# Loading the step registers of a merge block in four groups of eight between the matmuls

### What is the reference?

```python
h = jnp.maximum(_layernorm(x, axis=-1), 0.0)
x = x + _L1_gnn_ref(h, edge_weight1, L1_gnn_weight, edge_type_8, src, dst)   # relation messages
...
x = x + _L2_gnn_ref(h, edge_index, edge_attr_32, ...)                        # two attention convolutions
...
x = x + _L3_gnn_ref(h, edge_index, L3_gnn_W1, L3_gnn_b1, L3_gnn_W2, L3_gnn_b2)  # two graph convolutions
# in each:
out = jax.ops.segment_sum(msg, dst, num_segments=n)
```

### Which lines change?

The table `steps` gets another layout, so that the columns and the slots of four steps lie side by side, eight values in a row. Ahead of the block loop the registers of block 0 are loaded in four groups of eight. In a block, after each four steps the group that they used is loaded for the next block. The matmuls, their order and their waits stay as they are. (`PARTS` of the setup is only renamed to `banks`.)

```diff
--- before.py
+++ after.py
@@ -43,6 +43,7 @@
 HUGE = 3.0e38
 S = 16
 STAIRS = 74 * S
+PARTS = 4
 SLOT = 128
 BLOCKS = STAIRS // S
 QUARTERS = 4
@@ -231,7 +232,7 @@
         g.across = keep("across", [P, P])
         g.steep = keep("steep", [P, STAIRS])
         g.src_rows = keep("src_rows", [P, T], i32)
-        g.steps = keep("steps", [P, 3 * S], i32)
+        g.steps = keep("steps", [P, 2, PARTS, 2, S // PARTS], i32)
         g.blocks = keep("blocks", [P, 6], i32)
         setw(g, "gcn2", keep("w_gcn2", [P, 4 * D]))
         for name in ("bg1", "bg2"):
@@ -323,7 +324,7 @@
 
 
     w = g.w
-    PARTS = ((0, 512), (512, 1024), (1024, STAIRS))
+    banks = ((0, 512), (512, 1024), (1024, STAIRS))
     with Room(nc, g, "setup") as r:
         src_i, dst_i, next_i, later_i, type_i, some_i = (r.sb(n, [P, WIDE], i32) for n in ("src_i", "dst_i", "next_i", "later_i", "type_i", "some_i"))
         src, norm, etype, jump, src_row, dst_row, high, follow = (r.sb(n, [P, WIDE]) for n in (
@@ -464,9 +465,9 @@
                 link(v.tensor_tensor(moved[:, :], edge[:, 0:1], before[:, 0:1], ALU.subtract))
                 link(v.tensor_scalar(moved[:, :], moved[:, :], -float(D), float(S * D), ALU.mult, ALU.add))
                 link(v.tensor_scalar(at[:, :], node[:, :], node[:, 0:1], None, ALU.subtract))
-                v.tensor_scalar(g.steps[:, 0:S], edge[:, :], float(MID), None, ALU.mult)
-                v.tensor_scalar(g.steps[:, S:2 * S], at[:, :], float(SLOT), None, ALU.mult)
-                v.tensor_scalar(g.steps[:, 2 * S:3 * S], edge[:, :], float(D), None, ALU.mult)
+                for k, wide in enumerate((MID, D)):
+                    v.tensor_scalar(g.steps[:, k, :, 0, :], grouped(edge[:, :], S // PARTS), float(wide), None, ALU.mult)
+                    v.tensor_scalar(g.steps[:, k, :, 1, :], grouped(at[:, :], S // PARTS), float(SLOT), None, ALU.mult)
                 v.tensor_scalar(g.blocks[:, 0:1], node[:, 0:1], float(MID), None, ALU.mult)
                 link(v.tensor_scalar(ended[:, :], node[:, 0:1], float(S), 0.0, ALU.subtract, ALU.max))
                 v.tensor_copy(g.blocks[:, 2:3], ended[:, :])
@@ -481,12 +482,12 @@
             @block.tensor
             def _(pe):
                 pe.wait_ge(passed, QUARTERS)
-                for lo, hi in PARTS:
+                for lo, hi in banks:
                     nc.tensor.matmul(ps_steep[:, lo:hi], g.dst_wide[0:1, 0:P], ones_row[:, lo:hi], start=True, stop=False)
                     for q in range(QUARTERS):
                         nc.tensor.matmul(ps_steep[:, lo:hi], jump[0:RUNS, q * P:(q + 1) * P], past[q][0:RUNS, lo:hi],
                                          start=False, stop=(q == QUARTERS - 1))
-                for lo, hi in PARTS:
+                for lo, hi in banks:
                     for q in range(QUARTERS):
                         done = nc.tensor.matmul(ps_path[:, lo:hi], g.ones[0:RUNS, :], past[q][0:RUNS, lo:hi],
                                                 start=(q == 0), stop=(q == QUARTERS - 1))
@@ -969,6 +970,21 @@
 
 
 
+class Steps:
+
+
+    def __init__(self, nc, pe, g, name, kind, wide):
+        self.nc, self.pe, self.g, self.name, self.kind, self.wide = nc, pe, g, name, kind, wide
+
+    def load(self, m, part):
+
+        n = S // PARTS
+        regs = [self.nc.tensor.alloc_register(f"{self.name}_step{m}_{part}_{k}") for k in range(2 * n)]
+        self.nc.tensor.load(regs, self.g.steps[m:m + 1, self.kind, part, :, :].rearrange("p x n -> p (x n)"))
+        return ([self.pe.snap(x, donate=True, min_val=0, max_val=(T - 1) * self.wide) for x in regs[0:n]],
+                [self.pe.snap(x, donate=True, min_val=0, max_val=(S - 1) * SLOT) for x in regs[n:2 * n]])
+
+
 def merge_rows(nc, g, name, msgs, base, to, alpha=None):
 
 
@@ -1016,12 +1032,10 @@
             @block.tensor
             def _(pe):
                 pe.wait_ge(blanked, 1)
+                steps = Steps(nc, pe, g, name, 1, D)
+                parts = [steps.load(0, part) for part in range(PARTS)]
                 for m in range(BLOCKS):
                     k = m % 2
-                    regs = [nc.tensor.alloc_register(f"{name}_step{m}_{n}") for n in range(2 * S)]
-                    nc.tensor.load(regs, g.steps[m:m + 1, S:3 * S])
-                    slot = [pe.snap(x, donate=True, min_val=0, max_val=(S - 1) * SLOT) for x in regs[0:S]]
-                    of = [pe.snap(x, donate=True, min_val=0, max_val=(T - 1) * D) for x in regs[S:2 * S]]
                     if m >= 2:
                         pe.wait_ge(added, m - 1)
                     for h in range(S * SLOT // 512):
@@ -1029,11 +1043,17 @@
                     if alpha is not None and (m == 0 or ready_by(m) > ready_by(m - 1)):
                         pe.wait_ge(scaled, ready_by(m))
                     pe.wait_ge(hot_made, m + 1)
-                    for n in range(S):
-                        done = nc.tensor.matmul(ps[k][:, bass.ds(slot[n], SLOT)], hot[k][:, n, :],
-                                                each_group(msgs[:, bass.ds(of[n], D)], SLOT // D),
-                                                start=False, stop=(n == S - 1), skip_group_check=True)
-                    done.then_inc(summed, 1)
+                    for part in range(PARTS):
+                        of, slot = parts[part]
+                        for i in range(S // PARTS):
+                            n = part * (S // PARTS) + i
+                            done = nc.tensor.matmul(ps[k][:, bass.ds(slot[i], SLOT)], hot[k][:, n, :],
+                                                    each_group(msgs[:, bass.ds(of[i], D)], SLOT // D),
+                                                    start=False, stop=(n == S - 1), skip_group_check=True)
+                            if n == S - 1:
+                                done.then_inc(summed, 1)
+                        if m + 1 < BLOCKS:
+                            parts[part] = steps.load(m + 1, part)
 
             @block.vector
             def _(dve):
@@ -1669,12 +1689,10 @@
             @block.tensor
             def _(pe):
                 pe.wait_ge(blanked, 1)
+                steps = Steps(nc, pe, g, name, 0, MID)
+                parts = [steps.load(0, part) for part in range(PARTS)]
                 for m in range(BLOCKS):
                     k = m % 2
-                    regs = [nc.tensor.alloc_register(f"{name}_step{m}_{n}") for n in range(2 * S)]
-                    nc.tensor.load(regs, g.steps[m:m + 1, 0:2 * S])
-                    of = [pe.snap(x, donate=True, min_val=0, max_val=(T - 1) * MID) for x in regs[0:S]]
-                    to = [pe.snap(x, donate=True, min_val=0, max_val=(S - 1) * SLOT) for x in regs[S:2 * S]]
                     pe.wait_ge(hot_made, m + 1)
                     if m >= 2:
                         pe.wait_ge(added, m - 1)
@@ -1682,11 +1700,17 @@
                         nc.tensor.matmul(ps[k][:, h * 512:(h + 1) * 512], blank[:, 0:P], blank[:, :], start=True, stop=False, skip_group_check=True)
                     need = pe.value_load(g.blocks[m:m + 1, 1:2], min_val=1, max_val=STEPS)
                     pe.wait_ge(arrived, need)
-                    for n in range(S):
-                        done = nc.tensor.matmul(ps[k][:, bass.ds(to[n], SLOT)], hot[k][:, n, :],
-                                                each_group(msgs[:, bass.ds(of[n], MID)], SLOT // MID),
-                                                start=False, stop=(n == S - 1), skip_group_check=True)
-                    done.then_inc(summed, 1)
+                    for part in range(PARTS):
+                        of, slot = parts[part]
+                        for i in range(S // PARTS):
+                            n = part * (S // PARTS) + i
+                            done = nc.tensor.matmul(ps[k][:, bass.ds(slot[i], SLOT)], hot[k][:, n, :],
+                                                    each_group(msgs[:, bass.ds(of[i], MID)], SLOT // MID),
+                                                    start=False, stop=(n == S - 1), skip_group_check=True)
+                            if n == S - 1:
+                                done.then_inc(summed, 1)
+                        if m + 1 < BLOCKS:
+                            parts[part] = steps.load(m + 1, part)
 
             @block.vector
             def _(dve):
```

### What does the profiler show before the change?

How to read it: one execution, slowest core, us unless ns; L and a number is a source line. 1 busy time by engine, 2 the same in 40 slices (tenths; PEclk the granted TensorE clock), 3 DMA queues, 4 the chain that set the end, 5 groups by cost and what they waited for, 6 DMA issues and landing times. The chain is left out here.

```text
span 9683.4 us, 92868 instructions
## 1 busy us (share of the span) xinstructions
PE 5020.6 (52%) x28330; PEld 3919.5 (40%) x28330; DVE 5117.3 (53%) x6982; ACT 781.7 (8%) x1232; POOL 4346.4 (45%) x3738
## 2 busy tenths in 40 slices
PE   4553333320666784444468445555687611841387
PEld 2442111110222474444357345555577511740275
DVE  6995333335888764556576222222768600840157
ACT  0231000000000000112110000000003200000001
POOL 0588888870444104667620355554000276037404
PEclk9756666665555697667779776667899855975599
DMA  1473222228000253222236322222458600120007
GB/s 58 125 213 99 19 19 19 19 26 313 15 15 15 78 193 100 70 66 74 65 101 193 104 83 82 82 81 82 144 194 299 248 16 15 48 85 13 8 1 212
DMA packets 664206, 894.14 MB, mean 92 GB/s; under 512 B 437555, under 2 KB 450249, under 8 KB 662800
## 3 DMA queue, kind: packets, MB, share of 16 engines
q1 hardware_dynamic: 316112, 483.95, 16.3%
q10 hardware_dynamic: 191040, 303.84, 8.9%
q0 software_dynamic: 156800, 102.99, 7.2%
HBM read 492.49 MB, written 404.27 MB: 93 GB/s over the span
## 5 line engine op out<-in xcount | busy, mean ns | idle before, releaser
L803 POOL DMA_INDIRECT gc_msgs<-t,src_rows x784 | 785.1, 1001 | 1592.6 <-POOLq L143 928.8
L1686 PE MATMUL gc_ps<-gc_msgs,gc_hot 128*128 x4736 | 654.3, 287 | 828.7 <-issue 779.8
L1686 PEld LDWEIGHTS gc_ps<-gc_msgs,gc_hot 128*128 128x128 f32 x4736 | 609.4, 202 | 900.9 <-issue 900.6
L803 POOL DMA_INDIRECT at2s_ends<-h,src_rows x392 | 374.8, 956 | 964.1 <-POOLq L143 513.5
L803 POOL DMA_INDIRECT at1s_ends<-x,src_rows x392 | 412.4, 1052 | 742.0 <-POOLq L143 483.9
L1710 DVE TENSOR_TENSOR gcn_acc<-gcn_acc,gc_ps 128x512 f32 x148 | 101.8, 688 | 1168.1 <-remote 964.5
L843 POOL DMA_INDIRECT acc<-de_summed,de_put x392 | 662.2, 1689 | 121.4 <-issue 94.9
L588 PE MATMUL de_counts<-de_hot_col,de_hot_part 128*128 128x512 bf16 (+1 forms) x784 | 254.5, 516 | 888.9 <-DVE de_hot_col L575 888.9
L1181 PE MATMUL re_psR<-w_rel,re_hT 64*128 64x512 f32 x784 | 544.4, 1119 | 282.4 <-issue 229.6
L803 POOL DMA_INDIRECT re_rows<-x,src_rows x392 | 371.4, 947 | 471.7 <-DVEq L1121 358.3
L588 PEld LDWEIGHTS de_counts<-de_hot_col,de_hot_part 128*128 128x128 bf16 x784 | 109.2, 145 | 1014.9 <-DVE de_hot_col L575 895.5
(11 more groups left out here) (437 smaller groups left out, 12207.7 us busy)
## 6 DMA issues: line engine op xcount, KB each, us to landing
rew_win<-x SPq DMA_DIRECT2D x74, 544.0 KB, 5.0
at1w_win<-g SPq DMA_DIRECT2D x74, 544.0 KB, 4.9
at2w_win<-g SPq DMA_DIRECT2D x74, 544.0 KB, 4.9
x<-rew_win ACTq DMA_DIRECT2D x74, 512.0 KB, 5.0
h<-at1w_win ACTq DMA_DIRECT2D x74, 512.0 KB, 4.7
h<-at2w_win ACTq DMA_DIRECT2D x74, 512.0 KB, 4.8
gcn_acc<-t SPq DMA_DIRECT2D x8, 3200.0 KB
t<-dd_t ACTq DMA_DIRECT2D x49, 512.0 KB, 2.6
```

The lines of the kernel that those rows point to most:

```text
L803: nc.gpsimd.indirect_dma_start(buf[:, t * width:(t + 1) * width], None, table, bass.IndirectOffsetOnAxis(ap=rows[:, t:t + 1], axis=0)).the ...
L1686: done = nc.tensor.matmul(ps[k][:, bass.ds(to[n], SLOT)], hot[k][:, n, :], each_group(msgs[:, bass.ds(of[n], MID)], SLOT // MID), start=Fa ...
```

### How fast was the old version?

| what | before |
|---|---|
| time, median of 3 (lowest to highest) | 9687.91 us (9672.98 to 9707.03) |
| the profiled execution's own time | 9685.34 us |
| its span | 9683.4 us |
| busy: TensorE matmul, weight load | 5020.6 us (52%), 3919.5 us (40%) |
| busy: VectorE, GpSimd, ScalarE | 5117.3 us (53%), 4346.4 us (45%), 781.7 us (8%) |
| mean granted TensorE clock, share of full speed | 0.722 |
| relation merge, 3290 to 3716 us: matmul, weight load, VectorE busy | 342.41, 301.67, 262.95 of 426 us |
| the same stretch: granted clock, share of the DMA engines' time | 0.99, 0.58 |

### What was expected?

It took TensorE's instruction queue, not its array, as the bound: 210 us more in the merges, 60 in the last convolution and 10 in the first sum to 280 us, giving 9965 us, 8 in 10 between 9840 and 10110.

### Faster or slower?

Change in run time: +1.6%.

With the change the kernel takes 9852.09 us (median of 8 runs, 9821.77 to 9860.94) against 9688.85 us before (8 runs, 9668.87 to 9719.82): 1.0163 times as long, 95% interval 1.0145 to 1.0181. The profiled span grew by 161.1 us, from 9683.4 to 9844.5.

What follows compares the result with a forecast made beforehand.

Steps and rivals of the forecast that it cites:

- The queue is the bound, and the array isn't.: Relation merge: 32-register load about 3.05 us plus 2.2 us of step issue nearly fill the 5.65 us period; array idles 0.91.
- Moving the load between the matmuls hides nothing.: Merges and last convolution: the load stays on TensorE's queue, in order, without slack, so moving it hides nothing.
- A load of eight costs 0.72 to 0.85 us, so four cost 0.7 to 1.2 us more than one of 32.: Last convolution: four loads of eight take 2.9 to 3.4 us against 2.13 to 2.18, 0.7 to 1.2 more per block.
- The line from one register: TensorE's queue: straight line from 1 to 32 registers, 59 ns a register, 0.72 us for eight, 2.9 for four such loads.
- The same excess in the merges, 0.95 us a block.: Merges: about 0.95 us more on each of 222 blocks, 210 us in all.
- The convolutions.: Last convolution: 60 us more over 68 issue-bound blocks; first, partly held by its gathers and VectorE, perhaps 10 us more.
- The strongest way to the other side, eight registers for 0.4 us.: In 290 merge and convolution blocks, four loads take 1.6 us, saving 0.5 each: about 9540 us; chance of faster 0.11.

### Why was the prediction right, and where its size was off?

The kernel became 1.63% slower (1.0145 to 1.0181), 163 us. The main cause is that TensorE's instruction queue sets the pace of the blocks, and the loads now stand on it longer. In the last convolution four loads of eight registers take 2.41 us per block where one of 32 took 2.18; in the three merges they take 3.59 where it took 3.10. The period of a block rose with them: by 0.38 us in the convolution's tail (5.29 to 5.68) and by 0.53 us in the merges (5.61 to 6.14). In the merges the longer load time comes from the place and not from the split: with the same four loads at the top of the block it was 3.13 us.

The forecast of 9965 us was 113 us too high, and 9852 lies near the lower end of its range. That it lies in the range at all is partly luck. With the split alone, the four loads at the top of the block, the kernel became 1.01% slower, which beside 9688.85 us is 9787 us, below the range; the prediction gave the place between the matmuls no price.

*The queue is the bound, and the array isn't.* Right. The prediction read it from the length of the load and of the sixteen steps' issue, which together nearly fill a block's period, and from the array's idle time with nothing named but issue. With the loads left out after the first block, the convolution's tail fell from 5.29 to 4.43 us per block. In the merges it holds only by a little: without loads they fell from 5.61 to 5.48, because VectorE then waits for the next window (62.8 us in a stretch of 200). Much less could have been won than the 3.1 us of load per block suggest, even by hiding them fully.

*Moving the load between the matmuls hides nothing.* Right, and shown by itself in the convolution: one load of 32 put behind the twelfth step gave 5.27 us per block, the same as at the top (5.29). In the merges the place did worse than hide nothing, as told below. The Trainium skill (Perfetto Trace Analysis, section Sequencer Loop) has instructions for the engine pushed into a queue, and control instructions carried out by the sequencer itself. The trace agrees: in the kernel before, a load of the relation merge lasts from 3504.26 to 3507.27 us; the last register arithmetic of the steps ahead of it starts at 3504.04 and the next at 3507.35, while the matmuls issued earlier run until 3506.41.

*A load of eight costs 0.72 to 0.85 us, so four cost 0.7 to 1.2 us more than one of 32.* This is the step that was mis-sized. It drew straight lines from one register (0.31 us on this queue) and from two (0.54 us on VectorE's) to 32. Measured without other traffic, eight took 0.60 us and four 0.335. From four to eight registers that is 0.067 us each, and from eight to 32 (2.18 us) 0.066, but from one to four only 0.009. The line from one register spread that nearly free start over all 31 and came out too flat and too high at eight; the two-register load of another queue doesn't lie on the curve of this one. Four loads of eight thus cost 0.23 us more than one of 32, and the convolution's block grew by some 0.16 us beside the loads (3.11 to 3.27 us of other time). Three more loads bring three more pauses: with the four loads one behind the other, 0.06 us pass between one and the next.

*The same excess in the merges, 0.95 us a block.* Too large as a sum (0.53 measured, 115 us in all in place of 210), and made of another thing for the most part. With the four loads at the top of the block the merges took 5.84 us, 0.22 more than before, with nearly the same time in loads (3.13 us); the other 0.30 us came from where the loads stand. The prediction had no term for that: it saw that loads in the merges were longer (3.05 us against 2.18) and carried the excess over all the same. It is a hold. In the changed kernel the third load of a block, issued about 1.5 us after the store of the block before, ends 3.2 to 3.5 us after that store in nine blocks of ten, and takes 1.8 us where the others take 0.6. With the four loads at the top it is the first that is held: it takes 1.35 us in the median and ends at about the same time, 3.5 us after the store. With the window transfers cut to 64 columns the third load of the changed kernel took 0.60 us and the merges 4.95 us per block, the loads between the steps as in the changed kernel. The last four steps stand behind the held load, and with them the sums and the next store. A single load of 32 in that place, behind the twelfth step, was held longer still (3.80 us, where it takes 2.18 undisturbed) and made the kernel 2.25% slower.

*The convolutions.* 60 us were forecast for the last and 10 for the first. The traces show 15 and 31 us. The blocks that the queue bounds account for some 40 us of the two: about 26 in the last, where each block grew by 0.38 us and not by 0.95, and 14 in the first. The other 6 us lie in the blocks that wait for their gathers; whether the change has a part in them isn't shown.

*The strongest way to the other side, eight registers for 0.4 us.* At 0.60 us it failed, but not by far: below 0.545 us, a quarter of 2.18, the split by itself would have shortened the loads in the convolution.

What stays open is how the transfers hold a load, and what ends the hold. With the third load moved behind the last step the second load was held in its place and the kernel was still 1.16% slower, so the loop from held load to sums to the next store was seen in the trace but not separated from the hold as such. No run placed all loads outside the first 3.5 us after a store.

### What carries over to other kernels?

A load into registers is work of the queue that issues the matmuls; placing it among them hides it only if that queue has slack, which is read by adding up the queue's own instructions over a period, as the busy share of the engine doesn't hold them. Before a load is split, measure the load in the size that it will have, on the same queue: a line through other sizes came out a fifth to two fifths too high here. And before a load is hidden, ask what comes next: here the merges had 0.14 us per block to give. Where a load shares its time with large transfers, its place decides its length: the same third load took 1.78 us with them and 0.60 without.

### What did the runs show of the hardware that was not expected?

A register load from SBUF is held in the early part of large transfers. In the merges a load of eight that was issued 1.4 to 1.8 us after a store (512 KB) and a window load (544 KB) took 1.8 us in place of 0.60, and with transfers of about a sixteenth of the size it took 0.60 at the same moment. In the same blocks the loads issued some 0.3 and 4.0 us after the store took 0.60 in the median, although such transfers need about 5 us to land. The Trainium skill (SBUF — State Buffer, section SBUF: two separate sides) says that engine ports and DMA ports of SBUF can't contend with each other. The page speaks of engine ports; which side a register load of TensorE's queue uses, no run here shows. So the measurement neither bears the rule out nor refutes it: it shows that big transfers lengthen these loads, 1.78 us against 0.60.

The time of a load on this queue grows from four registers on: one took 0.309 us, four 0.335, eight 0.602 and 32 took 2.18.
